# First batch of a macaron block: half of its normalization on VectorE, its routing ahead of the next norm chain, combined latent weights in other PSUM banks

**Profiler page.** The page is one execution under the profiler, slowest core; times in us unless marked ns, Lnnn a source line. Parts: engine busy times, 40 slices in busy tenths (PEclk is TensorE's granted clock), DMA queues, the critical chain, the costliest instruction groups (busy, mean ns, idle before and its releaser), DMA issues.

```text
span 1616.0 us, 47776 instructions
## 1 busy us (share of the span) xinstructions
PE 1544.8 (96%) x19008; PEld 1023.5 (63%) x19008; DVE 1388.6 (86%) x2856; ACT 1227.6 (76%) x1711; POOL 1302.6 (81%) x912
## 2 busy tenths in 40 slices
PE   3999868999999999999999999999999999989999
PEld 2677634666666666666666666666666666656776
DVE  4546778999999999999999999999999998966443
ACT  3344367888888888888888888888888888884442
POOL 1555455999999999999999999999999997764555
PEclk9999989999999999999999999999999999999999
DMA  6333221112121211112121212111121212003444
GB/s 173 115 117 114 71 55 25 45 47 51 32 51 32 64 47 42 41 42 48 44 51 31 51 33 68 43 41 42 41 54 39 51 32 51 22 2 100 125 125 125
DMA packets 65627, 96.15 MB, mean 60 GB/s; under 512 B 11776, under 2 KB 24064, under 8 KB 65152
## 3 DMA queue, kind: packets, MB, share of 16 engines
q1 hardware_dynamic: 62320, 92.18, 21.6%
q10 hardware_dynamic: 3088, 0.92, 0.3%
HBM read 40.24 MB, written 2.36 MB: 26 GB/s over the span
## 4 chain that ended last, share of the span: by engine, by line
PE 78%; DVE 3%; ACT 2%; POOL 2%; issue 2%; DMA 1%; POOLq 0%; SPq 0%; DVEq 0%
PE ps L918 14%; PE ps L892 13%; PE ps L919 13%; PE ps L938 8%; PE ps L940 8%; PE ps L936 7%; PE ps L907 3%; PE ps L479 2%; PE ps L900 2%; PE ps L886 2%; PE ps L885 2%; POOL area L586 1%; DVE area L1051 1%; PE ps L463 1%; PE ps L464 1%
## 5 line engine op out<-in xcount | busy, mean ns | idle before, releaser
L1256 POOL TENSOR_TENSOR area<-area 128x1024 f16<-128x1024 f32 (+1 forms) x512 | 833.2, 1646 | 89.0 <-ACT area L1176 79.4
L1051 DVE TENSOR_REDUCE area<-ps 128x1 f32<-128x512 f32 x1024 | 664.5, 683 | 10.2 <-PE ps L892 7.6
L1174 ACT ACTIVATE area<-ps 128x1024 f16<-128x1024 f32 x512 | 525.1, 1026 | 141.6 <-PE ps L919 141.4
L938 PE MATMUL ps<-cv_all,area 128*128 128x64 f16 x4096 | 457.4, 195 | 0.0
L936 PE MATMUL ps<-cv_all,area 128*128 128x65 f16 x4096 | 455.6, 193 | 0.6 <-POOL area L1256 0.5
L940 PE MATMUL ps<-cv_all,area 128*128 128x65 f16 x4096 | 454.4, 193 | 0.0
L938 PEld LDWEIGHTS ps<-cv_all,area 128*128 128x128 f16 x4096 | 381.9, 97 | 78.9 <-issue 0.3
L936 PEld LDWEIGHTS ps<-cv_all,area 128*128 128x128 f16 x4096 | 384.5, 97 | 59.8 <-issue 9.0
L892 PE MATMUL ps<-area 128*128 128x512 f16 x1024 | 388.8, 380 | 5.6 <-DVE area L1051 5.4
L918 PE MATMUL ps<-area 128*128 128x512 f16 x1024 | 389.1, 380 | 2.3 <-ACT area L1176 0.6
L919 PE MATMUL ps<-area 128*128 128x512 f16 x1024 | 389.5, 380 | 0.0
(11 more groups left out here) (176 smaller groups left out, 2138.5 us busy)
## 6 DMA issues: line engine op xcount, KB each, us to landing
area<-area SPq DMA_DIRECT2D x384, 128.0 KB, 2.7
area<-f_w_rows_in_dram SPq DMA_DIRECT2D x128, 256.0 KB, 3.3
xg<-in_x SPq DMA_DIRECT2D x4, 512.0 KB, 7.8
out_x<-xg SPq DMA_DIRECT2D x3, 512.0 KB, 4.5
area<-in_wup SPq DMA_DIRECT2D x1, 1024.0 KB, 8.1
cs<-in_rope SPq DMA_DIRECT2D x1, 1024.0 KB, 8.9
area<-area SPq DMA_DIRECT2D x64, 2.0 KB
area<-in_wo ACTq DMA_DIRECT2D x1, 512.0 KB, 7.5
```

The source lines that it names most:

```text
L938: nc.tensor.matmul(o[:, 0:DH], p_hi[:, s % 4, c:c + P], latents[:, DH + 1:CV], start=False, stop=False, skip_group_check=True)
L1051: nc.vector.tensor_reduce(mx[:, hd, kh, qt:qt + 1], bank, AX.X, ALU.max).then_inc(s_mr, 1)
L1174: nc.scalar.activation(p_hi[:, s % 4, :], sc, ACT.Exp, scale=0.125).then_inc(s_e16, 1)
L1256: nc.gpsimd.tensor_tensor(p_lo[:, s % 4, c0:], src[:, (s // 2) % 2, :], p_hi[:, s % 4, c0:], ALU.subtract).then_inc(s_pp, 1)
```

**Timings so far.**

| what | value |
|---|---|
| time, median of 3 launches | 1619.16 us (1617.44 to 1619.26) |
| profiled execution: its own time | 1617.76 us |
| profiled execution: its span | 1616.0 us |
| PE (TensorE) busy | 1544.8 us, 96% of the span |
| DVE (VectorE) busy | 1388.6 us, 86% |
| ACT (ScalarE) busy | 1227.6 us, 76% |
| POOL (GpSimd) busy | 1302.6 us, 81% |
| share of the chain that ended last | PE 78%, DVE 3%, ACT 2%, POOL 2% |
| PE busy from 25.30 to 30.70 us | 0.00 of 5.40 us |
| PE busy from 38.00 to 43.00 us | 0.00 of 5.00 us |
| PE busy from 43.00 to 75.00 us | 31.25 of 32.00 us |

**Reference program.**

```python
x = x + 0.5 * ffn(layernorm(x), Wg, Wu, Wd, Wr, temperature)
x = x + attention(layernorm(x), ...)
x = x + 0.5 * ffn(layernorm(x), Wg, Wu, Wd, Wr, temperature)

def ffn(x, Wg, Wu, Wd, Wr, temperature):
    weights = routing_weights(x, Wr, temperature)      # sigmoid(x @ Wr / temperature), then 8 weights per token
    gate = einsum('btd,edi->beti', x, Wg)              # 8 experts, 128 inner columns each
    up = einsum('btd,edi->beti', x, Wu)
    e_out = einsum('beti,eid->betd', silu(gate) * up, Wd)
    return einsum('bte,betd->btd', weights, e_out)
```

**Patch.**

- VectorE normalizes tokens 512 to 1023 of the first batch right after its norm chain, while ScalarE does the first 512; ScalarE passes the signal on when both are done. Their transposes go to bank 6 and no longer wait for the first half's low half.
- ScalarE casts the router weights before the first transposed half, the gate weights before the routing's tanh, and the up weights after it.
- VectorE runs the routing chain of batch 0 by itself, and the norm chain of batch 1 behind it, where the two were interleaved.
- The combined latent weights are made in banks 6 and 7, four pairs of heads at a time. They are cast by two instructions of 128 partitions instead of four of 64, and the first low half is taken within the routing chain. The gates no longer wait for them; the first weight-row transpose does.
- TensorE's order becomes gates 0, weight rows 0, gates 1, weight rows 1. ScalarE's first silu stands behind both copies of weight rows.
- The two large loads on ScalarE's queue (256 KB and 512 KB) go behind the seven small ones.

```diff
             sp.dma_start(cs[:], rope).then_inc(s_rope, 16)
 
         def load_scalar(act):
-            act.dma_start(st_v.rearrange("p (j r) -> p j r", j=PAIRS), wuv.rearrange("(j p) r -> p j r", p=P)).then_inc(s_small, 16)
-            act.dma_start(st_o.rearrange("p (j d) -> p j d", j=PAIRS), wo.rearrange("(j p) d -> p j d", p=P)).then_inc(s_small, 16)
             act.dma_start(rtemp[:, 0:1], temp.rearrange("(p a) -> p a", a=1).broadcast_to([P, 1])).then_inc(s_small, 16)
             for r in range(2):
                 act.dma_start(wdn[:, 0, r, :], wdq).then_inc(s_small, 16)
                 act.dma_start(wdn[:, 1, r, :], wdkv).then_inc(s_small, 16)
             act.dma_start(lnsb[:, 0:1], lns.rearrange("(p a) -> p a", a=1)).then_inc(s_small, 16)
             act.dma_start(lnsb[:, 1:2], lnb.rearrange("(p a) -> p a", a=1)).then_inc(s_small, 16)
-
-        def high_halves(act):
-
-            for n, (src, hi, _) in enumerate(split):
-                act.wait_ge(s_w[n], 16)
-                nc.scalar.copy(hi, src).then_inc(s_hi, 1)
+            act.dma_start(st_v.rearrange("p (j r) -> p j r", j=PAIRS), wuv.rearrange("(j p) r -> p j r", p=P)).then_inc(s_small, 16)
+            act.dma_start(st_o.rearrange("p (j d) -> p j d", j=PAIRS), wo.rearrange("(j p) d -> p j d", p=P)).then_inc(s_small, 16)
+
+        def high_half(act, n):
+            src, hi, _ = split[n]
+            act.wait_ge(s_w[n], 16)
+            nc.scalar.copy(hi, src).then_inc(s_hi, 1)
...
         def latent_out_product(pe):
 
-            pe.wait_ge(s_small, 144)
-            for hh in range(2):
-                rows = slice(64 * hh, 64 * hh + 64)
-                for j in range(PAIRS):
-                    last = nc.tensor.matmul(ps[rows, 2 * hh + j // 4, D * (j % 4):D * (j % 4) + D],
-                                            st_v[rows, DH * j:DH * j + DH], st_o[rows, D * j:D * j + D],
-                                            start=True, stop=True)
-            last.then_inc(s_wc, 1)
-        wc_parts = [(slice(64 * hh, 64 * hh + 64), slice(4 * g, 4 * g + 4), 2 * hh + g) for hh in range(2) for g in range(2)]
-
-        def latent_out_high(act):
-            act.wait_ge(s_wc, 1)
-            for rows, js, bank in wc_parts:
-                nc.scalar.copy(wc_hi[rows, js, :], ps[rows, bank, :].rearrange("p (j d) -> p j d", d=D)).then_inc(s_wch, 1)
-
-        def latent_out_low(v):
-            for n, (rows, js, bank) in enumerate(wc_parts):
-                v.wait_ge(s_wch, n + 1)
-                nc.vector.tensor_tensor(wc_lo[rows, js, :], ps[rows, bank, :].rearrange("p (j d) -> p j d", d=D),
-                                        wc_hi[rows, js, :], ALU.subtract).then_inc(s_wcr, 1)
-
+            for g in range(2):
+                for hh in range(2):
+                    rows = slice(64 * hh, 64 * hh + 64)
+                    for j in range(4 * g, 4 * g + 4):
+                        last = nc.tensor.matmul(ps[rows, 6 + g, D * (j % 4):D * (j % 4) + D], st_v[rows, DH * j:DH * j + DH],
+                                                st_o[rows, D * j:D * j + D], start=True, stop=True)
+                last.then_inc(s_wc, 1)
+
+        def latent_out_high(act, g):
+            act.wait_ge(s_wc, g + 1)
+            nc.scalar.copy(wc_hi[:, 4 * g:4 * g + 4, :], ps[:, 6 + g, :].rearrange("p (j d) -> p j d", d=D)).then_inc(s_wch, 1)
+
+        def latent_out_low(v, g):
+            v.wait_ge(s_wch, g + 1)
+            nc.vector.tensor_tensor(wc_lo[:, 4 * g:4 * g + 4, :], ps[:, 6 + g, :].rearrange("p (j d) -> p j d", d=D),
+                                    wc_hi[:, 4 * g:4 * g + 4, :], ALU.subtract).then_inc(s_wcr, 1)
...
+            ROUTE_LINKS, WC_AT = 25, 14
+
+            def transposed(p, a):
+
+                return 6 if first and p == 0 and a == 1 else 7
...
                 def transpose(p, a):
 
                     pe.wait_ge(s_xn, 2 * p + (a + 1))
-                    if a == 1:
+                    if a == 1 and not (first and p == 0):
                         pe.wait_ge(s_xlo, 2 * p + 1)
                     elif p > 0:
                         pe.wait_ge(s_y, 2 * p - 1)
                     for j in range(4):
-                        last = nc.tensor.transpose(ps[:, 7, P * j:P * j + P], xn[:, a, j, :], ident[:])
+                        last = nc.tensor.transpose(ps[:, transposed(p, a), P * j:P * j + P], xn[:, a, j, :], ident[:])
                     last.then_inc(s_xT, 1)
...
                 if first:
-                    def weights_ready():
-                        pe.wait_ge(s_lo, 3)
+                    def weights_ready(n):
+                        pe.wait_ge(s_lo, n)
+
+                    def product():
+                        pe.wait_ge(s_small, 144)
+                        pe.wait_ge(s_xlo, 2)
+                        pe.wait_ge(s_zr, 1)
+                        latent_out_product(pe)
+
+                    def banks_ready():
+                        pe.wait_ge(s_wcr, 2)
                         pe.wait_ge(s_w[3], 16)
-                        pe.wait_ge(s_wcr, len(wc_parts))
                     start = [lambda: pe.sem_inc(s_dn, 2), lambda: pe.wait_ge(s_id, 2), lambda: transpose(0, 0), lambda: transpose(0, 1),
-                             lambda: pe.wait_ge(s_lo, 1), lambda: router(0), lambda: latent_out_product(pe), weights_ready,
-                             lambda: gate_up(0, 0, 0), lambda: gate_up(1, 0, 1), lambda: weight_rows(0, 0), lambda: weight_rows(0, 1)]
+                             lambda: weights_ready(1), lambda: router(0), product, lambda: weights_ready(3), lambda: gate_up(0, 0, 0),
+                             lambda: pe.wait_ge(s_wcr, 1), lambda: weight_rows(0, 0), lambda: gate_up(1, 0, 1), lambda: weight_rows(0, 1),
+                             banks_ready]
                     return start, [lambda: turns(turn)]
...
                 def hi(p, a):
                     act.wait_ge(s_xT, 2 * p + (a + 1))
-                    nc.scalar.copy(xt_hi[:, bass.ds(p * S + 512 * a, 512)], ps[:, 7, :]).then_inc(s_xhi, 1)
+                    nc.scalar.copy(xt_hi[:, bass.ds(p * S + 512 * a, 512)], ps[:, transposed(p, a), :]).then_inc(s_xhi, 1)
...
+                def half_normed():
+                    act.wait_ge(s_xn, 1)
+                    act.wait_ge(s_xnd, 1)
+                    act.sem_inc(s_xn, 1)
+
                 def tanhs():
                     tanh_z(0)
                     tanh_dist(0)
                 start = [lambda: normed(0, 0), lambda: normed(0, 1), lambda: hi(0, 0), lambda: hi(0, 1)]
                 if first:
-                    start = [lambda: load_scalar(act)] + start + [lambda: high_halves(act), lambda: act.wait_ge(s_c0, 2), tanhs,
-                                                                  lambda: latent_out_high(act), lambda: silu(0, 0, 0)]
-                    return start, [lambda: rows(0, 0), lambda: rows(0, 1), lambda: turns(turn)]
+                    start = [lambda: load_scalar(act)] + [start[0], half_normed, lambda: high_half(act, 0)] + start[2:] + [
+                        lambda: high_half(act, 1), lambda: act.wait_ge(s_c0, 2), tanhs, lambda: high_half(act, 2),
+                        lambda: latent_out_high(act, 0), lambda: latent_out_high(act, 1)]
+                    return start, [lambda: rows(0, 0), lambda: rows(0, 1), lambda: silu(0, 0, 0), lambda: turns(turn)]
...
                 def lo(p, a):
                     v.wait_ge(s_xhi, 2 * p + (a + 1))
                     cols = bass.ds(p * S + 512 * a, 512)
-                    nc.vector.tensor_tensor(xt_lo[:, cols], ps[:, 7, :], xt_hi[:, cols], ALU.subtract).then_inc(s_xlo, 1)
...
+                def normed_here():
+                    v.wait_ge(s_rstd, 1)
+                    for n in range(4, TB):
+                        at_n = slice(TB + n, TB + n + 1)
+                        last = nc.vector.tensor_scalar(xn[:, 1, n - 4, :], xg[:, 1, n, :], rstd[:, at_n], nmr[:, at_n], ALU.mult, ALU.add)
+                    last.then_inc(s_xnd, 1)
+
                 def start():
                     constants(v)
                     v.wait_ge(s_x[0], 16)
                     parts, at_ = norm(v, 1, 1, s_ch, 0, s_rstd, in_psum)
                     for f in parts:
                         f()
+                    normed_here()
                     v.wait_ge(s_small, 144)
                     nc.vector.reciprocal(rtemp[:], rtemp[:]).then_inc(s_rt, 1)
                     v.wait_ge(s_rt, 1)
@@ -739,12 +761,13 @@
                     route_parts = route(0)
                     for f in norm_parts[:TB]:
                         f()
-                    norm_parts = norm_parts[TB:]
-                    while norm_parts or route_parts:
-                        for parts in (route_parts, norm_parts):
-                            if parts:
-                                parts.pop(0)()
-                    latent_out_low(v)
+                    for n, f in enumerate(route_parts):
+                        f()
```

(12 more changed lines are left out.)

**Forecast.** The first 43 us were taken as bound by a chain from transposes to the DRAM broadcast, not a busy engine. Waits of 1.7 and 5.55 us (7.2 in all) plus some tenths from loads gave 7.5 us, so 1611.6 us, range 1608.0 to 1615.8.

**Effect.** The edit saved 0.55% of the run time.

The changed kernel took 1609.3 us (median of 4 launches, 1608.42 to 1610.45), the kernel before 1618.3 us (4 launches, 1617.22 to 1619.26). The ratio is 0.9945, with a 95% interval from 0.9928 to 0.9962: 9.0 us faster, between 6 and 12 by the interval.

The account below looks back on a forecast made before the run.

Parts of the forecast that it names:

- That the gain reaches the end: Behind the first 43 us: TensorE is nearly always busy, so what the starting chain gives up should reach the end.
- 1.7 us from the second transposes: Second transposes, first batch: their 1.72 us wait goes; router and combined product move up by 1.7 us.
- 5.55 us from the gates: Between combined product and first gates: TensorE's 5.55 us wait goes; gates follow the product at about 23.6 us.
- The routing chain keeps up: VectorE's routing chain, ended at 28.1 us before: should end near 26 us, about when the first gates do.
- The mis-sized term: First gates to second weight-row copy: same pieces, 6.4 us before, give about 30 us; GpSimd's first product 7.2 us earlier.
- The order of loads: Loads at the start: input some tenths of a us sooner; the late large transfer is free up to 14.8 us.
- The rival on the clock: Denser start dips the granted clock: another slice at 8 tenths costs 4 us, three 12 us (1624 us); slower 0.03.

**Why the prediction was right, and where it was off.**

**The main cause.** The change took 9.0 us off a kernel of 1618.3 us, and the largest single part of it, a little under half, is one wait that went: TensorE no longer stands idle between the combined latent product and the first gates. It stood there 5.55 us before, until VectorE, behind its whole routing chain (over at 28.09 us), had taken the low halves of the latent weights (2.61 us from 28.01 us on). Now it goes straight on. With that wait alone put back into the changed kernel TensorE stood 4.11 us and the kernel took 1613.8 us against 1618.66 for the kernel before beside it: 4.9 us of the gain were left and 4.1 lost. With the whole part on the latent weights (other banks, the gates free of them, the new order of the product and of TensorE's pieces) put alone into the kernel before, it took 1612.75 us against 1618.66, 5.9 us of the gain. The rest comes from what feeds the routing chain, which sets the pace once the gates are out of the way: TensorE waits 1.57 us for its last link before it turns the routing weights into rows.

**That the gain reaches the end.** Right. The prediction argued that TensorE is nearly always busy from 43 us on, so that whatever the starting chain gives up should reach the end. In seven kernels the lead over the kernel before at the second batch's routing and the lead of the whole span agree within 0.25 us.

**1.7 us from the second transposes.** The prediction took 1.7 us off for VectorE's half of the normalization and the second bank together. Nearly right. The router started at 16.69 us instead of 18.21, 1.52 us earlier; counted from the first statistics, which began 0.28 us later, it is 10.50 us instead of 12.30, 1.80 us less. With both halves normalized by ScalarE again and everything else kept, the logits lost 0.46 of the 1.53 us by which they had come forward. So VectorE's half gives about 0.5 us; the rest is put down to the second bank, which frees the second transposes from the first half's subtraction, though the bank was not run alone.

**5.55 us from the gates.** The prediction let the combined product come 1.7 us earlier and the gates follow it at about 23.6 us without their old wait of 5.55. The wait went as forecast, but the gates started at 22.55 us, and two steps ahead of them were off. The product came forward by 0.98 us only (17.95 us for 18.93): in its new banks it has to wait until VectorE has read the router's logits from bank 7, and TensorE stood 0.47 us for it, where the product had followed the router at once. That wait had been put at nothing. And the product shrank from 6.29 to 4.67 us, which had not been foreseen either. That the gates came within 1.1 us of the forecast owes something to luck, as the two misses point opposite ways. The shorter product is the new order of the 64-row products: with the old order alone put back it took 6.26 us. With the old order the second batch's routing came 1.30 us later (0.27 of it a later load): TensorE's lead of 1.57 us over the routing chain was gone, and the chain itself waited 0.62 us for the first group of latent weights.

**The routing chain keeps up.** The chain of VectorE instructions that ends in the routing weights was to keep pace with the gates. Its end was forecast near 26 us and came at 26.07. That it would end "about when the first gates do" was off: these ended at 24.65 us. Running it apart from the next norm chain is worth having: interleaved again, it took 7.57 us instead of 6.80, and the second batch's routing came 1.94 us later.

**The mis-sized term.** The prediction let the same pieces of TensorE in the new order take as long as before, 6.4 us from the first gates to the second copy of weight rows, which put the copy at about 30 us, and so 7.2 us at GpSimd's first product. Measured: 28.58 us, and 8.62 us at the product (32.94 for 41.56). The term took TensorE's pieces at their old durations and in their old places. Before, the twelve gate and up matmuls ran from 30.77 to 35.42 us, most of them 0.43 us apart, after TensorE had stood idle. Now the first six ran from 22.55 to 24.65 us and the other six from 26.65 to 28.11 us, the last three of the first and all of the others about 0.21 us apart: 3.6 us instead of 4.65. The second weight rows started 1.26 us behind the first, as TensorE waited for the first copy; now the second gates start 0.43 us behind the first weight rows and hide that copy, which gives 0.8 us. With the gates 1.05 us earlier that makes about 3.0 us, of which the wait for the routing chain took 1.57 back: 1.4 us, the distance from 30 to 28.6. Behind GpSimd's first product 0.6 us were lost again, to the clock: TensorE ran at half clock (granted 0.50) for 5.5 us instead of 4.6, and the same instructions from its restart to the second batch's transposes took 6.55 us instead of 5.94.

**The order of loads.** Wrong in sign. The prediction expected the input some tenths of a us sooner and the large transfers last for free. The input came 0.28 us later (6.19 for 5.91 us), and VectorE waited until 15.06 us for the last large transfer, past the 14.81 us at which the first high half was done. With the large loads first again the weight rows came 0.50 us earlier and the second batch's routing 0.82: by this one trace the change would be better without this part. The launch, 1609.2 us, lies within the changed kernel's 1608.42 to 1610.45 and does not decide it.

**The rival on the clock.** A further slice of 40 us at a lower clock was named as the way to slower. The page of the changed kernel does read 8 tenths in its first slice, where the kernel before has 9, and 9 in all but one of the others:

```profile
PEclk8999989999999999999999999999999999999999
```

This is no further slow stretch, as it was meant: the half clock behind the broadcast now lies in the first 40 us, where before it lay from 41.5 us on, in the second slice. What it cost more than before is the 0.6 us above.

The time itself came out well: the forecast of 7.5 us stood against 7.8 in the profiled spans and 9.0 in the medians. In part that is luck, as the misses partly cancelled: about 1.4 us too little at GpSimd's first product, 0.6 us too much behind it, and some 0.3 us for the order of loads that had the wrong sign.

**What to carry to other kernels.**

Where a result that is needed late holds buffers that the critical chain needs early, move it to other buffers rather than make it faster: the latent weights are needed in the attention only, and making them in the four banks that the gates use next kept TensorE standing 5.55 us; with this wait put back the kernel lost 4.1 us. Look too at what lies in the new banks: here the logits in bank 7 held the product back by 0.47 us, which does not show in the time only because TensorE later waits 1.57 us for the routing chain in any case. After such a move ask at once which wait is next (here the routing chain), since from then on everything put between its links counts in full: with the next norm chain interleaved, the weight rows came 1.58 us later and the second batch's routing 1.94 us. And measure a change of the start at a marker behind the whole start, not at its first visible event: here the distances between kernels at GpSimd's first product and at the second batch's routing differed by up to 1.3 us, and the latter agreed with the end within 0.25 us.

**What the runs showed of the hardware.**

- Matmuls on partitions 0 to 63 and 64 to 127 overlap when they stand next to each other in program order: the same 16 float32 products took 6.26 us with one change of halves and 4.67 us with three. The Trainium skill, in "TensorE: Matmul & The Clock Gate", part 3, has it for tiles of different row groups; the trace agrees, and here groups of four products per half were enough. In the changed kernel both halves of a group write to the same bank. The page "TensorEngine Tiling (Array Packing)" of the Trainium skill, under its restrictions, says that different row tiles cannot access one bank at the same time; no slowing by it is seen here, where the two halves also differ in the partitions they write: 9 instructions touch the half us from 19.45 us on, as many as where the other kernel changes halves and banks at once.
- How long TensorE stood in front of the first weight rows went with the clock behind them. Where it had stood 1.57 or 1.89 us the next gate and up matmuls ran 0.21 us apart (granted clock 1.00 from 26 to 30 us), and the second copy began 2.4 us behind the start of the weight rows; where it had stood 2.10, 2.49 or 2.76 us they ran 0.43 us apart (granted clock 0.50 behind the weight rows), and the copy began 4.05 us behind it, in all three kernels. No run varied this wait alone. Of these 1.7 us part comes back, as less of the half clock is left behind the broadcast: from the weight rows to the second batch's tanh it was 25.0 and 25.3 us in the first two kernels, 25.7 us in the other three.
- The granted clock in the profile reads 1.00 for the first gates of the kernel before (30 to 34 us), yet these matmuls stand 0.43 us apart, as in the stretches that read 0.50. In the first microseconds of a span the spacing of equal matmuls is the better witness.
